# Layer 1 expert blocks: first product with the weights held in TensorE and the tokens streamed

**Profiler page.** How to read it: one execution, slowest core, us unless ns; L and a number is a source line. 1 busy time by engine, 2 the same in 40 slices (tenths; PEclk the granted TensorE clock), 3 DMA queues, 4 the chain that set the end, 5 groups by cost and what they waited for, 6 DMA issues and landing times.

```text
span 694.0 us, 18903 instructions
## 1 busy us (share of the span) xinstructions
PE 641.4 (92%) x6536; PEld 507.9 (73%) x6536; DVE 393.3 (57%) x1280; ACT 337.5 (49%) x675; POOL 252.5 (36%) x477
## 2 busy tenths in 40 slices
PE   8898998999999999999999999979999998999960
PEld 6666777667899999999996555556777766778630
DVE  3879899874443232222223222568899886764317
ACT  4555666531555545554541111348777653445430
POOL 6122455433233211211121111215467553787540
PEclk9999999999999999999999999999999999999985
DMA  9133466651123111101116100420022233455229
GB/s 218 48 125 125 158 194 212 211 189 56 62 77 93 40 39 31 39 31 39 33 39 149 32 24 17 150 109 32 33 85 80 71 101 109 150 165 150 89 58 358
DMA packets 50478, 69.74 MB, mean 101 GB/s; under 512 B 7751, under 2 KB 37831, under 8 KB 50387
## 3 DMA queue, kind: packets, MB, share of 16 engines
q1 hardware_dynamic: 41276, 49.66, 23.4%
q0 software_dynamic: 6528, 17.90, 7.2%
q10 hardware_dynamic: 2583, 0.98, 0.6%
HBM read 46.28 MB, written 22.23 MB: 99 GB/s over the span
## 4 chain that ended last, share of the span: by engine, by line
PE 74%; DVE 14%; issue 4%; DMA 4%; POOL 1%; ACT 1%; ACTq 0%; SPq 0%; DVEq 0%; POOLq 0%
PE ps L2016 17%; PE ps L1960 17%; PE ps L1944 13%; PE ps L1730 4%; DVE m_rows L1143 3%; PE ps L1668 3%; PE ps L1722 3%; PE ps L1768 3%; PE ps L1685 2%; PE ps L1744 2%; PE ps L1696 2%; DVE x_sb L1127 2%; DVE ctx_q L1160 2%; PE ps L1992 1%; DMA w_all<-ys_dram 1%
## 5 line engine op out<-in xcount | busy, mean ns | idle before, releaser
L2016 PE MATMUL ps<-w_all,share 128*128 (+3 forms) x576 | 137.0, 381 | 1.8 <-ACT w_all L1026 1.0
L2016 PEld LDWEIGHTS ps<-w_all,share 128*128 128x128 f32 (+3 forms) x576 | 97.1, 178 | 20.5 <-issue 4.7
L687 POOL DMA_INDIRECT ys_dram<-share,dest_i x36 | 37.5, 1041 | 204.2 <-DVE share L1505 204.0
L1944 PE MATMUL ps<-w_all,share 128*128 (+1 forms) x336 | 97.3, 430 | 1.9 <-DVE share L1289 1.5
L655 POOL DMA_INDIRECT xs_dram<-xn,slot_now x64 | 66.4, 1037 | 67.8 <-PE ps L1731 15.9
L1960 PEld LDWEIGHTS ps<-share,w_att 128*128 128x128 f32 x768 | 89.4, 192 | 1.3
L1960 PE MATMUL ps<-share,w_att 128*128 128x128 f32 x768 | 89.6, 275 | 0.0
L1944 PEld LDWEIGHTS ps<-w_all,share 128*128 128x128 f32 (+1 forms) x336 | 53.4, 166 | 34.3 <-issue 8.0
L1143 DVE TENSOR_REDUCE m_rows<-ps 128x8 f32<-128x960 f32 x64 | 70.5, 1141 | 9.4 <-PE ps L1685 9.1
L632 POOL TENSOR_SCALAR nm<-mv 128x1 f32<-128x1 f32 (+1 forms) x48 | 11.6, 242 | 112.0 <-DVE mv L1183 74.4
L1286 DVE SCALAR_TENSOR_TENSOR xid<-share,be 128x1 f32<-128x1 f32 x36 | 7.8, 217 | 74.2 <-PE ps L1768 67.3
(11 more groups left out here) (254 smaller groups left out, 1318.3 us busy)
## 6 DMA issues: line engine op xcount, KB each, us to landing
w_all<-ys_dram SPq DMA_DIRECT2D x16, 512.0 KB, 6.9
w_all<-gate SPq DMA_DIRECT2D x8, 688.0 KB, 5.1
w_all<-up SPq DMA_DIRECT2D x8, 688.0 KB, 6.4
w_all<-down SPq DMA_DIRECT2D x8, 640.0 KB, 7.1
w_all<-w SPq DMA_DIRECT2D x16, 256.0 KB
share<-xs_dram SPq DMA_DIRECT2D x28, 129.0 KB, 2.0
w_all<-xs_dram SPq DMA_DIRECT2D x28, 129.0 KB, 2.2
out<-x_sb SPq DMA_DIRECT2D x8, 256.0 KB, 5.4
```

The costliest lines, as they stand in the source:

```text
L687: g.indirect_dma_start(ys_dram, bass.IndirectOffsetOnAxis(ap=dest_i[:, w:w + 1], axis=0), block_y(l, j), None).then_inc(stored(l, j)[0], 16)
L1944: i = t.matmul(ps[0:r, bank, 0:w], xgT[:, k, 0:r], w_all[:, bass.ds(off + (k * UPW[l] + col - EW[l]), w)], start=(k == 0), stop=(k == KT - 1))
L2016: i = t.matmul(ps[0:n, 6, 0:D], h[:, 0:n], w_all[0:r, bass.ds(off + (KT * UPW[l] + c * D - EW[l]), D)], start=(c == 0), stop=(c == KD[l] - 1))
```

**Old kernel.**

| What | Value |
|---|---|
| time, median of three runs | 701.03 us |
| profiled execution's own time, and its span | 695.7 us, 694.0 us |
| PE busy | 641.4 us, 92% of the span |
| DVE, ACT, POOL busy | 57%, 49%, 36% |
| PE's share of the chain that ended last | 74% |
| first product (L1944), all blocks of both layers that use it, PE busy | 97.3 us |
| PE busy in 617 to 650 us (mostly full blocks of layer 1) | 32.78 of 33.00 us |
| PE busy in 668 to 694 us (results fetched, added, stored) | 2.17 of 26.00 us |

**Computes.**

```python
x = x + tanh(g_xattn[0]) * _L0_xattn_ref(_layernorm(x), ctx, ctx, mask, ...)
x = x + tanh(g_ffn[0])   * _L0_ffn_ref(_layernorm(x), ...)     # 8 experts, hidden 688
x = x + tanh(g_xattn[1]) * _L1_xattn_ref(_layernorm(x), ctx, ctx, ...)
x = x + tanh(g_ffn[1])   * _L1_ffn_ref(_layernorm(x), ...)     # 8 experts, hidden 256

def _L1_ffn_ref(x, router_w, w1_all, w2_all):
    x_flat = x.reshape(-1, c)                                  # 2048 tokens x 256
    top_k_logits, top_k_idx = top_k(x_flat @ router_w.T, 2)
    router_probs = softmax(top_k_logits)
    hidden = square(relu(einsum('nc,ecd->ned', x_flat, w1_all)))
    out_all = einsum('ned,edc->nec', hidden, w2_all)
    return sum(take(out_all, top_k_idx) * router_probs)
```

**Modification.** Blocks 2 to 27 of layer 1 take the first product with 128 x 128 pieces of the weights held and 128 columns of tokens streamed, so that it comes out with the hidden units on the partitions, and VectorE's square writes it where the second product reads it. These blocks have no transposes of hidden rows and no eviction of them. The weights of the first product come from DRAM, 256 KB for each of these blocks, into a ring of six, on the same semaphore as the block's rows. The buffer of the transposed hidden rows goes from two to three. In both layers VectorE now copies the transposed rows before it computes the block's token numbers.

```diff
--- before.py
+++ after.py
@@ -355,8 +355,11 @@
 
         def loads(l, j):
 
-            n = [sum(1 if i < FULL else 2 for i in range(j % NSEM, z, NSEM)) for z in (BLOCKS, j + 1)]
-            return n[0] * l + n[1]
+            def of(layer, i):
+                return (1 if i < FULL else 2) + (1 if layer == 1 and by_weights(1, i) else 0)
+
+            whole = sum(of(0, i) for i in range(j % NSEM, BLOCKS, NSEM))
+            return whole * l + sum(of(l, i) for i in range(j % NSEM, j + 1, NSEM))
 
         def stored(l, j):
 
@@ -381,7 +384,7 @@
                 [(c, c * P, P) for c in range(KD[1])]]
         assert KD == [6, 2] and REST <= HALF and HID[1] == KD[1] * P
 
-        WS0 = (4, BLOCKS)
+        WS0 = (4, 2)
 
         def by_weights(l, j):
 
@@ -397,6 +400,14 @@
         stage_up = w_att[:, 2:4, :, :].rearrange("p a k n -> p (a k n)").rearrange("p (k n) -> p k n", k=KT)
         stage_end = q_flat[:, 1008:1008 + KT * 3 * P].rearrange("p (k n) -> p k n", k=KT)
         assert 1008 + KT * 3 * P <= 2 * KT * 2 * S - DX
+
+        held_at = (NE - 3) * EW[0] + RING * DX
+        held_w = w_all[:, held_at:held_at + NSEM * KT * HID[1]].rearrange("p (u k n) -> p u k n", u=NSEM, k=KT)
+        assert held_at + NSEM * KT * HID[1] <= kv_at
+
+        def hT_at(j):
+
+            return KD[1] * (j % 3)
 
         def set_bank(j, n):
 
@@ -491,6 +502,14 @@
                     row = sp.value_load(xrow_i[0:1, j:j + 1], min_val=0, max_val=NE * REGION)
                     n = P if j < FULL else HALF
                     sp.dma_start(block_x(l, j)[0:n, :], xs_dram[bass.ds(row, n), :]).then_inc(L_xg[j % NSEM], 16)
+                    if l == 1 and by_weights(1, j):
+                        if j >= WS0[1] + NSEM:
+                            sp.wait_ge(b_up, 4 * BLOCKS + j - NSEM + 1)
+                        first_row = sp.value_load(woff_i[0:1, j:j + 1], min_val=EW[1], max_val=NE * EW[1])
+                        sp.dma_start(held_w[:, j % NSEM, :, :],
+                                     experts[1][0].rearrange("e i (q n) -> (e i q) n", q=HID[1] // 64)[
+                                         bass.ds(first_row - EW[1], EW[1]), :].rearrange(
+                                             "(k p q) n -> p k (q n)", k=KT, p=P)).then_inc(L_xg[j % NSEM], 16)
                     if j >= FULL:
                         row = sp.value_load(srow_i[0:1, j - FULL:j - FULL + 1], min_val=0, max_val=NE * REGION)
                         sp.dma_start(block_x(l, j)[HALF:P, :], xs_dram[bass.ds(row, HALF), :]).then_inc(L_xg[j % NSEM], 16)
@@ -1015,8 +1034,8 @@
 
                 def hT_evac(j):
                     a.wait_ge(b_hT, 2 * OLD0 + by_tokens(1, j) + 1)
-                    need(a, b_y, BLOCKS + j - 1)
-                    a.copy(hT[:, KD[1] * (j % 2):KD[1] * (j % 2) + KD[1], :],
+                    need(a, b_y, BLOCKS + j - 2)
+                    a.copy(hT[:, hT_at(j):hT_at(j) + KD[1], :],
                            ps[:, 4, 0:HID[1]].rearrange("p (c n) -> p c n", c=KD[1])).then_inc(e_hT, 1)
 
                 def y_evac(j):
@@ -1029,7 +1048,7 @@
                     a.wait_ge(b_up, 4 * BLOCKS + j + 1)
                     a.wait_ge(e_h, 2 * BLOCKS + j - 1)
                     a.activation(act_pair[:, j % 2, :], ps[:, j % 2, 0:HID[1]], ACT.Relu).then_inc(e_act, 1)
-                    if j >= 1:
+                    if j >= 1 and not by_weights(1, j - 1):
                         hT_evac(j - 1)
                     if j >= 2:
                         y_evac(j - 2)
@@ -1282,11 +1301,11 @@
                     v.wait_ge(b_x, J + 1)
                     if j == 0:
                         v.wait_ge(d_l1, 14 * (l + 1))
+                    need(v, b_up, 4 * j if l == 0 else 4 * BLOCKS + j)
+                    v.tensor_copy(xgT[:, :, :], ps[:, 2 if j == 0 else 7, 0:KT * P].rearrange("p (k n) -> p k n", k=KT)).then_inc(e_x, 1)
                     need(v, g_dest, J - RING + 1)
                     v.scalar_tensor_tensor(out=xid[:, w:w + 1], in0=rows[:, D + 1:D + 2], scalar=be[:, j:j + 1],
                                            in1=rows[:, D:D + 1], op0=ALU.not_equal, op1=ALU.add).then_inc(d_xid, 1)
-                    need(v, b_up, 4 * j if l == 0 else 4 * BLOCKS + j)
-                    v.tensor_copy(xgT[:, :, :], ps[:, 2 if j == 0 else 7, 0:KT * P].rearrange("p (k n) -> p k n", k=KT)).then_inc(e_x, 1)
 
                 B0, G0 = NB * l, NU * l
                 if l == 0:
@@ -1615,8 +1634,13 @@
                             v.wait_ge(d_l2, 2 * LIST2)
                         x_evac(j + 1)
                     v.wait_ge(e_act, 2 * BLOCKS + j + 1)
-                    v.wait_ge(b_hT, 2 * OLD0 + j - 1)
-                    v.tensor_tensor(h_pair[:, j % 2, :], act_pair[:, j % 2, :], act_pair[:, j % 2, :], ALU.mult).then_inc(e_h, 1)
+                    if by_weights(1, j):
+                        v.wait_ge(b_y, BLOCKS + j - 2)
+                        squares = hT[:, hT_at(j):hT_at(j) + KD[1], :].rearrange("p c n -> p (c n)")
+                    else:
+                        need(v, b_hT, 2 * OLD0 + by_tokens(1, j - 1) if j else 0)
+                        squares = h_pair[:, j % 2, :]
+                    v.tensor_tensor(squares, act_pair[:, j % 2, :], act_pair[:, j % 2, :], ALU.mult).then_inc(e_h, 1)
                     beside1(j)
 
                 run_blocks(l, (blk0, blk1)[l])
@@ -1974,6 +1998,16 @@
                     chunk(2, 1, stage_end, 1).then_inc(b_up, 1)
                     chunk(2, 2, stage_end, 2).then_inc(b_up, 1)
 
+                def up_held(j):
+
+                    t.wait_ge(e_x, BLOCKS + j + 1)
+                    t.wait_ge(e_act, 2 * BLOCKS + j - 1)
+                    for c in range(KD[1]):
+                        for k in range(KT):
+                            i = t.matmul(ps[:, j % 2, c * P:(c + 1) * P], held_w[:, j % NSEM, k, c * P:(c + 1) * P], xgT[:, k, :],
+                                         start=(k == 0), stop=(k == KT - 1))
+                    i.then_inc(b_up, 1)
+
                 def h_t0(j):
 
                     t.wait_ge(e_h, 2 * j + 2)
@@ -2012,7 +2046,7 @@
                         t.wait_ge(*((d_lg, G1) if l == 0 else (a_x2, G1)))
                     for c, _, r in DOWN[l]:
                         n = P if j < FULL else HALF
-                        h = hT[0:r, c + KD[1] * (j % 2) * l, :]
+                        h = hT[0:r, c + hT_at(j) * l, :]
                         i = t.matmul(ps[0:n, 6, 0:D], h[:, 0:n],
                                      w_all[0:r, bass.ds(off + (KT * UPW[l] + c * D - EW[l]), D)],
                                      start=(c == 0), stop=(c == KD[l] - 1))
@@ -2066,14 +2100,17 @@
 
                 def blk1(j, u, first, last):
                     offs[j] = weights(j) if j else first_off
-                    up(j, offs[j])
+                    if by_weights(1, j):
+                        up_held(j)
+                    else:
+                        up(j, offs[j])
                     if j == 0:
                         x2_t(G1 - 1)
                     if not last:
                         block_t(j + 1)
                     if j == 0:
                         out_proj(G1)
-                    if j >= 1:
+                    if j >= 1 and not by_weights(1, j - 1):
                         h_t1(j - 1)
                     if j >= 2:
                         down(j - 2, offs[j - 2])
```

**Predicted.** The prediction took TensorE to bound the kernel where the change acts: 3.8 us saved, less 1.3 for block 13's weights and 0.3 of early gain lost in that wait, left 2.2 us, so 698.8 us, range 696.0 to 703.0.

**After the run.** New time over old: 1.0081, so slower.

The changed kernel took 707.27 us (median of 7 runs, 705.21 to 708.27) against 701.03 us (7 runs, 698.85 to 706.16) before: a ratio of 1.0081, interval 1.0054 to 1.0109. It is slower, and outside the forecast range of 696.0 to 703.0 us. The profiled execution of before, 695.7 us, is quicker than every timed one and 5.3 us under the median; that of after, 708.27 us, is its slowest. So the totals of two traces are not subtracted here; times come from the medians, and the traces show where TensorE waited.

The account below looks back on a forecast made before the run.

Parts of the forecast that it names:

- the new first product saves 0.15 us a block: Layer 1, blocks 2 to 27: dropping the transposes saves 0.22 us, the eight-instruction first product adds 0.07, so 0.15 us a block.
- TensorE bounds the full blocks: Full blocks where the change acts: 2.16 us each, all of it PE work on the chain.
- the price of the weights' load: Block 13: 256 KB of weights must land before its transposes, 1.0 us at 264 GB/s, 1.3 us with their issue.
- moved well ahead: Blocks 13 to 27: the weights' rows of 1 KB are moved well ahead, a reason to hold DMA saturation less likely.
- The way to slower that was named: Blocks 13 to 27 run at the rate of saturated DMA engines, losing 3.6 us: 704.5 us; slower had chance 0.20.
- the pace of 2.4 us a block: Blocks 13 to 27 if DMA engines saturate: 2.4 us each instead of 2.16.
- The copy ahead of the token numbers: Both layers: copying the rows first gives back little, since first products waited only 1.5 us for that copy in all.
- The forecast gain of 3.8 us: Layer 1: 0.15 us saved in each of 26 blocks, 3.8 us, before what block 13 takes back.

**Why the prediction was wrong.**

The main cause: every load with an address from a register keeps SyncE for about 1.2 us (1.15 us in the 13 loads of the kernel before, 1.23 us in the first 24 of the changed one), and the change gave it 26 more. It then needs 2.33 us for a block that TensorE can work off in 1.97 us. The numbers that show it: with the 26 loads kept but only an eighth of their bytes moved the kernel took 705.25 us; with the loads left out 697.6 us (both take the first products from weights of expert 0 that lie in SBUF); with all their bytes moved, but from a fixed address, which cuts a block on SyncE to 1.63 us, 696.34 us; changed kernel 707.27 us, before 700.2 to 701.1 us.

- That the new first product saves 0.15 us a block was right in kind and a bit small: eight instructions of 128 columns took 0.89 us and not 0.93, and an undisturbed step went from 2.16 to 1.97 us. That TensorE bounds the full blocks was true before the change and no longer after it: SyncE needs 2.33 us for a block at best and 2.46 us in the mean from block 13 to block 28.
- The step that failed is the price of the weights' load. The prediction priced it by bytes over the queue's rate (1.0 us), made 1.3 us with the issue, paid once at block 13, the first block whose rows SyncE cannot ask for well ahead. All other issues were put at nothing, and the weights taken as "moved well ahead". The price of issuing was in the trace of before: 13 loads of rows in 14.18 us, 1.15 us from one to the next. With it, SyncE's block comes to 2.3 us, above TensorE's 2.0, so nothing is moved well ahead. The 11 extra loads ahead of the pads (rows of zeros that SyncE writes before it loads block 13) come to 12.7 us. SyncE's two waits there, 8.5 and 4.8 us, add up to 13.3 us, but not all of it can be given: the pads' landing must still be waited for, and took 1.89 us in the kernel with weights held only up to block 12. That leaves 11.4 us, an estimate from these rows, and block 13 late by over 1 us. It came later still, as the 24 loads took 14.6 us more than the 13 of before: its rows were asked for 35.24 us after the transposes of block 0 instead of 31.05, and TensorE stood 5.8 us ahead of it.
- The way to slower that was named, DMA engines that saturate, with 704.5 us, is the wrong one. They were busier (0.83 of 590 to 608 us after, 0.45 before), but with all the bytes loaded from a fixed address their share reached 0.98 in that stretch, and the kernel's median, 696.34 us, is the lowest of all. With an eighth of the bytes their share was 0.44 to 0.56, and the kernel took 705.25 us. That the pace of 2.4 us a block named with it lies near SyncE's 2.46 is chance.
- The late start of block 13 is only a part. With weights held from block 13 on, where the pads and block 13 have nothing ahead of them, the kernel still took 702.73 us against 700.18, with nine waits of TensorE for the weights, and TensorE took 38.13 us from block 13 to block 28 where SyncE took 38.50 for their loads. With weights held only up to block 12 it took 702.17 us against 701.09 (ratio 0.9995 to 1.0054, so not clear of no change), with one wait of 4.4 us.
- The copy ahead of the token numbers was expected to give little, as TensorE had waited 1.5 us for that copy in all. Alone it took 2.1 us off (699.0 us against 701.09; ratio 0.9928 to 0.9990). Where they come from is not shown: the trace of that kernel has TensorE's first products wait 1.5 us for the copy as before, and of the 1.5 us by which it is ahead at block 13, 1.23 are a fall of the granted clock behind block 0 that only the trace of before has.
- The forecast gain of 3.8 us is not seen whole even without the loads: 697.6 us is 2.6 us under 700.18, and the order of the copy alone gave 2.1. The intervals, some 1.3 us on either side for the one and 2.2 for the other, do not say how much the new product gives. From the transposes of block 0 to those of block 13 it gave next to nothing: 32.02 us with the new product and no loads, 32.11 with the order alone.

The Trainium skill, "Perfetto Trace Analysis", section "What 'DMA-bound' means", counts the sequencer that issues DMAs among the bounds, apart from the DMA engines, and gives as its sign a track that is solid DMA slices. The runs agree on the bound but not on the sign: SyncE was the bound while its DMA slices filled only 0.3 to 0.4 us of each 1.2. The Trainium skill's page "DMA: Bandwidth & Descriptors", section "Issuing engines are not separate DMA queues", calls the time to initiate a DMA usually small beside the DMA itself. Here it was not: about 1.2 us of SyncE for a transfer that landed in 2.75 us, with several in flight, and the measurement decides.

**What to carry to other kernels.**

Price a new DMA twice, by the bytes on the DMA engines and by the time that its issuing engine needs from one start to the next, register reads included; then compare the second with the period of the block and with the waits that the engine still has to give. Here a load that goes through a register address cost SyncE the same with 32 KB as with 256 KB (2.28 and 2.33 us for a block), so fewer and larger ones, or an address known ahead, pay where fewer bytes do not. Work that queues in order behind the new loads, such as the pads and the load of block 13 here, is late by their sum less the waits that stood ahead of it; and a wait that also covers a landing cannot be given whole.

**What was not expected of the hardware.**

- The wait at block 13 also cost TensorE its clock. In the trace after, the granted clock over the stretches ahead of, right behind and later than the 5.8 us wait:

```profile
613.00:620.00 7.00, 1.30 (x9) 0.97 (x8) 0.84 (x4) 0.97 (x3) 4.82 (x7) 0.92 0.59 186
620.00:625.00 5.00, 4.77 (x18) 4.33 (x19) 2.59 (x13) 0.76 (x2) 1.43 (x2) 0.50 0.67 199
625.00:632.00 7.00, 7.00 (x47) 6.45 (x46) 4.81 (x21) 2.27 (x6) 4.38 (x6) 0.95 0.68 200
```

  TensorE had stood nearly idle (1.30 us busy of 7), and 0.50 is the lower of its two levels, 1.2 GHz. The second product took 1.71 us there instead of 0.86 and the first 1.71 instead of 0.89. Blocks 13 and 14 took 3.89 and 2.78 us (transposes at 620.23, 624.12, 626.90), 2.7 us more than two steps of 1.97. What of this was on the path that set the end, beside SyncE's own pace, was not separated. The trace before has a smaller case: behind a wait of 1.26 us ahead of block 0's transposes the granted clock was 0.72 and then 0.61 over 5.0 us, and the first product took 2.07 us where the trace with only the copy moved, with a wait of 0.47 us and the clock at 1.00, has 1.12.
- Some executions have a stretch of 2 to 4 us in which VectorE and ScalarE stand still for something that the trace does not name. It shows in kernels with the weights' loads and without any of them: idle time of 3.4 us before VectorE's copy in the changed kernel, around 640 us (group by line; "remote" is another core or a queue that the profile does not know):

```profile
L1305 DVE COPY share<-ps 128x256 f32<-128x256 f32 x36 | 15.3, 424 | 47.2 <-PE ps L1792 38.4 <-issue 4.8 <-remote 3.4
```

  In the kernel with only the copy moved, this copy was idle 4.0 us at 621.63 us for the same unnamed cause:

```profile
621.63 0.42 DVE L1286 COPY share<-ps 128x256 f32<-128x256 f32 x1 [4.01 <-remote]
```

  The profiled execution of before shows none, which would fit its being 5.3 us under the median. What it is stays open.
